# Attention scores on 32-row tiles in four PSUM banks, with shared banks elsewhere and work moved off VectorE

## The chip, the cores and the metric

One core of a Trainium2 chip runs the whole kernel. The metric is the device time of the kernel in microseconds (us), the median over several executions.

## The reference

One transformer block with adaptive layer norm. There are 128 sequences (B) of 32 tokens (N) with 128 features (D), 16 heads of 8 features each (H, HD) and a hidden layer of 512. All is float32.

```python
ada = (c @ W_ada + b_ada)[:, None, :]
shift1, scale1, gate1, shift2, scale2, gate2 = jnp.split(ada, 6, axis=-1)
h = _layernorm(x) * (1.0 + scale1) + shift1
Q, K, V = (h @ Wq + bq), (h @ Wk + bk), (h @ Wv + bv)   # each reshaped to B, N, 16, 8
scores = einsum('bqhd,bkhd->bhqk', Q, K) / sqrt(8)
attn_out = einsum('bhqk,bkhd->bqhd', softmax(scores), V).reshape(B, N, D) @ Wo + bo
x = x + gate1 * attn_out
h = _layernorm(x) * (1.0 + scale2) + shift2
return x + gate2 * (gelu(h @ W1 + b1) @ W2 + b2)
```

## The kernel before

The 4096 tokens are cut into 8 tiles of 512 tokens (`NS` = 8, `T` = 512); a tile holds 16 sequences, which are 4 groups of 4 sequences x 32 tokens on the 128 partitions. A "unit" u is one layer norm of one tile: units 0 to 7 are the first layer norm of tiles 0 to 7, units 8 to 15 the second. Each engine has its program written out by hand, one after the other in the file, and semaphores alone tie them together, so the order of the work on each engine is the order of its own text. After a setup, all engines run `attend(t)` for t = 1 to 7 (attention of pairs of groups n = 2t and 2t + 1, mixed with the projections of later tiles and the output projection of the tile before), and then `feed(t)`, the two feed-forward products.

The way of one unit: VectorE computes mean and variance (`bn_stats`, `bn_aggr` in `finish_stats`, and one small addition of epsilon, `var`, line 896). GpSimd takes the power -1/2 (`rstd_of`, line 273), subtracts the mean and multiplies (lines 299 and 305, `xn`). TensorE transposes (`xn_transposes`, line 402) into the PSUM bank `ps_x`. Then `h` is scaled: by VectorE straight from PSUM (`scale_h`, line 904), or, for the units in `COPIED` = (3, 4, 5), copied by ScalarE (`copy_h`, line 745) and multiplied by GpSimd (line 315). GpSimd adds the shift (line 317), ScalarE rounds to a high part (`high_of_h`, line 779) and GpSimd makes the low part (`low_of_h`, line 321). The projections are three products of high and low parts (`split_product`, lines 409 to 412).

The scores: the keys are spread ("expanded") so that one product of queries with a mostly zero key matrix gives the scores of several heads. With `RT` = 2, the 128 rows of features are cut in two row tiles of 64 rows, each with 8 heads (`HR`), and `kexp` holds 8 slots. `scores(n)` (line 454) issues 2 x 4 x 2 = 16 products of 64 rows x 32 columns of weights with 256 moving columns; each float32 product is two MATMUL records in the trace, so 32 for one n. They fill two banks (`ps_s`). VectorE then takes the maximum of each head (`max_of`, line 920) and subtracts it (`less`, line 927), ScalarE takes the exponential (`exps`, line 759), TensorE transposes it in two halves through the bank `ps_p` (`prob_transposes`, line 464), ScalarE copies each half out (`take_probT`, line 765), and `values(n)` (line 478) multiplies with the expanded values into `ps_o` (64 records of 32 weight columns and 36 moving columns). VectorE divides by the sums (`normalize_heads`, lines 941 and 945).

The output of the tile before goes through `ps_b`: `attn_transposes`, a copy by ScalarE (`take_attnT`), `out_project` (line 496), `gate1` on VectorE (line 955), `branch_transposes` (line 502), and `add_attention` on VectorE (line 974). The eight PSUM banks are thus `ps_s` (2), `ps_p`, `ps_o`, `ps_x`, `ps_k`, `ps_q` and `ps_b`.

In `attend(t)` TensorE issues: transposes of probabilities (n-1, first half), branch transposes (t-2), `xn` transposes (t+2), probabilities (n-1, second half), Q projection, `values(n-1)`, `scores(n+1)`, probabilities (n, first half), attention transposes (t-1), V projection, probabilities (n, second half), K projection (t+2), output projection (t-1), `values(n)`, `scores(n+2)`.

The rest that the change touches: the setup of `kexp` (`place_k`, `clear_k`), `kbias`, the bias of the output projection (`out_bias`), and `take_conditions`. At t = 6 GpSimd also makes the low parts of the feed-forward weights (`w_lo`, line 372), for which `up(0, 0)` in `attend(7)` waits.

## Time and profile before

| | us |
|---|---|
| time, median of 3 runs (160.42 to 162.34) | 160.56 |
| the profiled execution's own time | 160.12 |
| its span in the trace | 158.2 |
| TensorE busy | 144.0 (91%) |
| VectorE busy | 138.3 (87%) |
| ScalarE busy | 113.8 (72%) |
| GpSimd busy | 100.6 (64%) |

The span is the time from the first to the last recorded instruction; the own time is 1.9 us longer. Attention fills about 24 to 102 us of the span and the feed-forward part the rest. PE is TensorE, PEld its weight loads, DVE VectorE, ACT ScalarE, POOL GpSimd. The clock granted to TensorE was 0.997 of full over the span.

### The profile page before, as it was taken

How to read it: one execution, taken by the hardware profiler on the slowest of the kernel's cores; microseconds unless marked ns; L12 is line 12 of the kernel's file. 1: busy time of each engine (PE TensorE's matmuls, PEld its weight loads, DVE VectorE, ACT ScalarE, POOL GpSimd, SP SyncE). 2: the span in 40 equal slices, each digit the busy share in tenths (PEclk: the TensorE clock that was granted, in tenths of full speed). 3: DMA queues.
4: the chain of work that ended last, by engine and by line, in shares of the span. 5: the costliest groups of instructions: out<-in, count | busy, mean ns of one | idle time of the engine just before them, and what ended most of it. 6: DMA issues, size and time to landing. Idle time of an engine off the chain costs nothing.

```text
span 158.2 us, 5414 instructions
## 1 busy us (share of the span) xinstructions
PE 144.0 (91%) x2135; PEld 104.2 (66%) x2135; DVE 138.3 (87%) x316; ACT 113.8 (72%) x186; POOL 100.6 (64%) x104
## 2 busy tenths in 40 slices
PE   5967889798989899999999989799999999999992
PEld 5743366466757667676675746587788688878861
DVE  4997999689999899999999999899998996747863
ACT  1879766575695876757977358789597968688950
POOL 8689995573582690842907958979239798945100
PEclk9999999999999999999999999999999999999998
DMA  4950353263645465455445300000021020202213
GB/s 139 268 175 2 82 130 75 47 159 82 107 112 108 75 141 87 81 139 87 75 82 92 77 23 2 0 6 0 0 66 56 15 66 0 66 0 70 66 42 90
DMA packets 13542, 11.82 MB, mean 75 GB/s; under 512 B 1855, under 2 KB 11342, under 8 KB 13518
## 3 DMA queue, kind: packets, MB, share of 16 engines
q1 hardware_dynamic: 12158, 10.24, 29.5%
q10 hardware_dynamic: 1360, 1.25, 2.9%
q8 instruction: 17, 0.28, 0.8%
q14 instruction: 7, 0.06, 0.1%
HBM read 3.35 MB, written 2.10 MB: 34 GB/s over the span
## 4 chain that ended last, share of the span: by engine, by line
PE 46%; POOL 21%; DVE 12%; issue 9%; ACT 7%; DMA 2%; ACTq 2%; DVEq 0%
PE ps_p L464 6%; PE ps_s L454 6%; POOL hT L317 5%; PE ps_o L478 4%; POOL rstd L273 4%; POOL h_lo L321 3%; POOL xn L305 3%; DVE smax L920 3%; POOL xn L299 3%; PE ps_b L496 3%; ACT probT L765 2%; PE ps_k L412 2%; PE ps_p L518 2%; DMA x_sb<-in_x_dram 2%; PE ps_x L402 2%
## 5 line engine op out<-in xcount | busy, mean ns | idle before, releaser
L765 ACT ACTIVATE probT<-ps_p 128x512 f32<-128x512 f32 x32 | 19.1, 596 | 18.1 <-PE ps_p L464 18.1
L969 DVE TENSOR_TENSOR hid_lo<-hid,hid_hi 128x512 fp32r<-128x512 f32 x32 | 24.9, 782 | 7.7 <-ACT hid L791 7.6
L317 POOL TENSOR_TENSOR hT<-hT,adaT 128x512 f32<-128x512 f32 x15 | 17.4, 1159 | 20.8 <-DVE hT L904 20.6
L321 POOL TENSOR_TENSOR h_lo<-hT,h_hi 128x512 fp32r<-128x512 f32 x14 | 18.3, 1307 | 11.3 <-ACT h_hi L779 11.3
L464 PE MATMUL ps_p<-ident,prob 128*128 128x128 f32 x128 | 20.4, 282 | 2.9 <-ACT probT L765 2.9
L464 PEld LDWEIGHTS ps_p<-ident,prob 128*128 128x128 f32 x128 | 13.6, 140 | 12.4 <-issue 10.8
L920 DVE TENSOR_REDUCE smax<-ps_s 128x32 f32<-128x1024 f32 x16 | 19.5, 1218 | 2.3 <-PE ps_s L454 2.2
L454 PE MATMUL ps_s<-kexp,qT 64*32 64x256 f32 x512 | 18.1, 382 | 3.0 <-issue 1.2
L927 DVE TENSOR_TENSOR sdif<-ps_s,smax 128x1024 f32<-128x1024 f32 x16 | 19.6, 1222 | 0.5
L273 POOL TENSOR_TENSOR rstd<-var,minus_half 128x4 f32<-128x4 f32 (+1 forms) x17 | 18.1, 1062 | 0.8 <-DVE var L1003 0.4
L305 POOL TENSOR_TENSOR xn<-xn,rstd 128x512 f32<-128x512 f32 x15 | 17.0, 1135 | 1.1
L759 ACT ACTIVATE prob<-sdif 128x1024 f32<-128x1024 f32 x16 | 16.9, 1058 | 0.3 <-DVE sdif L927 0.3
L478 PEld LDWEIGHTS ps_o<-vexp,probT 128*32 128x32 f32 x1024 | 10.6, 109 | 8.9 <-issue 6.8
L299 POOL TENSOR_TENSOR xn<-x_sb,mv 128x512 f32<-128x512 f32 x15 | 16.3, 1087 | 0.0
L779 ACT ACTIVATE h_hi<-hT 128x512 fp32r<-128x512 f32 x14 | 8.9, 634 | 9.7 <-POOL hT L317 7.7
L884 DVE BATCH_NORM_STATS2 bn<-x_sb 128x6 f32<-128x128 f32 x64 | 14.0, 274 | 0.4 <-DMA x_sb<-in_x_dram 0.4
L454 PEld LDWEIGHTS ps_s<-kexp,qT 64*32 64x32 f32 x512 | 8.2, 106 | 7.0 <-issue 3.5
L478 PE MATMUL ps_o<-vexp,probT 128*32 128x36 f32 x1024 | 12.4, 199 | 0.0
L790 ACT ACTIVATE hid_hi<-ps_s,biasT 128x512 fp32r<-128x512 f32 x16 | 11.0, 689 | 0.9 <-PE ps_s L412 0.8
L791 ACT ACTIVATE hid<-ps_s,biasT 128x512 f32<-128x512 f32 x16 | 11.1, 692 | 0.0
L315 POOL TENSOR_TENSOR hT<-hT,adaT 128x512 f32<-128x512 f32 x3 | 3.2, 1053 | 9.8 <-ACT hT L745 9.8
L402 PE MATMUL ps_x<-ident,xn 128*128 128x128 f32 x60 | 9.0, 273 | 0.4 <-POOL xn L305 0.4
(170 smaller groups left out, 357.7 us busy)
## 6 DMA issues: line engine op xcount, KB each, us to landing
kexp<-kTm SPq DMA_DIRECT2D x49, 64.0 KB, 2.4
vexp<-vx SPq DMA_DIRECT2D x32, 72.0 KB, 2.4
x_sb<-in_x_dram SPq DMA_DIRECT2D x7, 256.0 KB, 4.3
out_dram<-x_sb SPq DMA_DIRECT2D x7, 256.0 KB, 2.3
w_sb<-in_L_cond_W_dram SPq DMA_DIRECT2D x2, 256.0 KB, 3.3
kexp<-kTm ACTq DMA_DIRECT2D x7, 64.0 KB, 2.6
x_sb<-in_x_dram SPq DMA_DIRECT2D x2, 128.0 KB, 2.8
wada_sb<-in_L_cond_W_ada_dram ACTq DMA_DIRECT2D x1, 256.0 KB, 4.4
```

Source lines behind the costliest of these rows:

```text
L273: pool.tensor_tensor(rstd[:, c], var[:, c], minus_half[:, 0:c.stop - c.start], ALU.pow).then_inc(rstd_ready, 1)
L299: pool.tensor_tensor(xn3, x3, along_features(mv[:, c, 0]), ALU.subtract).then_inc(xn_sub, 1)
L305: pool.tensor_tensor(xn3, xn3, along_features(rstd[:, c]), ALU.mult).then_inc(xn_ready, 1)
L317: pool.tensor_tensor(h, h, ada(SHIFT2 if u >= NS else SHIFT1, u % NS), ALU.add).then_inc(h_ready, 1)
L321: pool.tensor_tensor(h_lo[u % 2][:, :], hT[u % 2][:, :], h_hi[u % 2][:, :], ALU.subtract).then_inc(hlo_ready, 1)
L454: last = nc.tensor.matmul(ps_s[b * N:(b + 1) * N, o:o + HR * N], qT[p][rows, q], kexp[p][rows, :, q], start=True, stop=True)
L464: last = nc.tensor.transpose(ps_p[:, g * P:(g + 1) * P], prob[n % 2][:, o:o + P], ident[:, :])
L478: last = nc.tensor.matmul(ps_o[b * N:(b + 1) * N, o:o + Q4 * VW], probT[n % 2][:, j, g * P + b * N:g * P + (b + 1) * N], vexp[p][:, :, ((n ...
L765: nc.scalar.activation(probT[n % 2][:, j, :], ps_p[:, :], ACT.Copy).then_inc(probT_ready, 1)
L920: nc.vector.tensor_reduce(smax[n % 2][:, :], pair_heads(ps_s), axis=AX.X, op=ALU.max).then_inc(max_ready, 1)
L927: nc.vector.tensor_tensor(pair_heads(sdif[n % 2]), pair_heads(ps_s), smax[n % 2][:, :].unsqueeze(2).to_broadcast([P, 2 * H, N]), ALU.subtr ...
L969: nc.vector.tensor_tensor(hid_lo[:, c, :], hid[:, c, :], hid_hi[:, c, :], ALU.subtract).then_inc(hid_lo_ready, 1)
```

## The change

1. Scores. `RT` is 4: four row tiles of 32 rows, 4 heads each, so `kexp` has 4 slots instead of 8. `scores(n)` is 32 products of 32 rows x 32 columns of weights with 128 moving columns (64 records). Each row tile writes its own bank, so `ps_s` has four banks, half filled. Maximum and subtraction read the same 1024 elements over four banks. The setup places 4 slots instead of 8 for each half of tile 0 and clears fewer.
2. Banks. `ps_x` and `ps_b` are gone. Transposes of units 1 to 9 and of the attention output go into `ps_k` (unit 3: `ps_q`), the output projection into `ps_p`, the branch transposes into `ps_o`; later ones into two of the score banks. Each sharing adds waits (below).
3. VectorE. `scale_h` of units 6 to 9 becomes copy and multiplication (`COPIED` = 3 to 9), the addition of epsilon of units 5 to 15 goes to GpSimd, as do the two small `kbias` products; `out_bias` moves to the setup.
4. Order. ScalarE copies `h` between the two halves of the probabilities instead of behind them; VectorE does `add_attention` between the maximum and the subtraction instead of behind both; `take_conditions` comes earlier.

```diff
-    RT = 2
+    RT = 4
-        ps_s = pb("ps_s", 2)
+        ps_s = pb("ps_s", RT)
+        s_banks = [ps_s[:, r * T:(r + 1) * T] for r in range(RT)]
+        ps_ff = [ps_q[:, :], ps_k[:, :], s_banks[0], s_banks[1]]
+        late_x, late_b = s_banks[2], s_banks[3]
+        def x_bank(u):
+            return ps_q[:, :] if u == 3 else ps_k[:, :] if u < NS + 2 else late_x
+        def branch_bank(t):
+            return ps_o[:, :] if t < NS - 2 else late_b
+        def attn_bank(t):
+            return ps_k[:, :] if t < NS - 1 else late_b
+        def out_bank(t):
+            return ps_p[:, :] if t < NS - 1 else late_b
-        COPIED = (3, 4, 5)
-        K0_DVE = 3
+        COPIED = range(3, NS + 2)
+        K0_DVE = 1
# GpSimd, rstd_units
+                    if u > 4:
+                        pool.wait_ge(mv_ready, u + 2)
+                        pool.wait_ge(var_ready, u + 1)
+                        pool.tensor_scalar(var[:, c], mv[:, c, 1], EPS, None, ALU.add).then_inc(var_ready, 1)
# TensorE, xn_transposes, units 4 to 9
+                    pe.wait_ge(k_ready, min(u - 1, NS - 1))
+                    pe.wait_ge(attnT_ready, u - 3)
# TensorE, project_k
+                    pe.wait_ge(attnT_ready, t - 2)
# TensorE, prob_transposes
+                if n % 2 and j == 0 and n > 1:
+                    pe.wait_ge(z_ready, (n - 1) // 2)
# TensorE, values
+                if n % 2 and 1 < n < PAIRS - 1:
+                    pe.wait_ge(x2_ready, n // 2)
# TensorE, out_project
+                if t < NS - 1:
+                    pe.wait_ge(probT_ready, 4 * t + 6)
-                nc.tensor.matmul(ps_b[:, :], wo_sb[:, :], attnT[:, :], start=True, stop=True).then_inc(wo_ps, 1)
+                nc.tensor.matmul(out_bank(t), wo_sb[:, :], attnT[:, :], start=True, stop=True).then_inc(wo_ps, 1)
# ScalarE, attend
                 take_probT(n - 1, 0)
+                copy_h(t + 2)
                 take_probT(n - 1, 1)
-                if t + 2 in COPIED:
-                    copy_h(t + 2)
# VectorE, attend
-                less_max(n)
+                max_of(n)
                 if t > 1:
                     add_attention(t - 2)
-                if t + 2 not in COPIED:
-                    scale_h(t + 2)
+                less(n)
```

How the rows of VectorE stand in the second part of attention, from one maximum of an even n to the subtraction of the odd one (`smax` maximum, `sdif` subtraction, `x_sb` the attention branch added to x, `hT` the scaling of h, `rsum` and `attn` the division). Before:

```order
L920 TENSOR_REDUCE smax<-ps_s 128x32
L927 TENSOR_TENSOR sdif<-ps_s,smax 128x1024
L974 TENSOR_TENSOR x_sb<-ps_b,x_sb 128x512
L904 TENSOR_TENSOR hT<-ps_x,adaT 128x512
L884 BN_STATS bn<-x_sb 128x6 x2
L941 RECIPROCAL rsum<-ps_o 128x32
L945 TENSOR_TENSOR attn<-ps_o,rsum 128x256
```

The same place now:

```order
L967 TENSOR_REDUCE smax<-ps_s 128x32
L1021 TENSOR_TENSOR x_sb<-ps_o,x_sb 128x512
L974 TENSOR_TENSOR sdif<-ps_s,smax 128x1024
L930 BN_STATS bn<-x_sb 128x6 x2
L988 RECIPROCAL rsum<-ps_o 128x32
```

The scaling is gone, and the addition stands ahead of the subtraction.

ScalarE at the same place (`probT` copies of transposed probabilities, `prob` exponential, `qT` query copy). Before:

```order
L765 ACTIVATE probT<-ps_p 128x512 x2
L759 ACTIVATE prob<-sdif 128x1024
L750 ACTIVATE qT<-ps_q,biasT 128x512
L779 ACTIVATE h_hi<-hT 128x512
L765 ACTIVATE probT<-ps_p 128x512
```

And now:

```order
L815 ACTIVATE probT<-ps_p 128x512
L795 ACTIVATE hT<-ps_k 128x512
L815 ACTIVATE probT<-ps_p 128x512
L809 ACTIVATE prob<-sdif 128x1024
```

One copy of h stands between the two copies of probabilities.

## Rows read from the trace of the kernel before

**Rows 1.** Windows from even maximum to even maximum: length, PE, PEld, DVE, ACT, POOL busy, clock.
```profile
38.45:48.75 10.30, 9.55 (x227) 6.57 (x228) 9.81 (x22) 7.38 (x12) 6.42 (x6) 1.00 0.57 111
...
59.32:69.46 10.14, 10.14 (x233) 6.99 (x233) 9.94 (x23) 7.32 (x11) 5.37 (x5) 1.00 0.55 105
69.46:79.59 10.13, 10.13 (x233) 6.98 (x233) 9.93 (x22) 7.81 (x13) 5.37 (x5) 1.00 0.49 84
sum 41.14, PE 39.92 PEld 27.53 DVE 39.46 ACT 30.20 POOL 23.57; mean PE 9.98 PEld 6.88 DVE 9.87 ACT 7.55 POOL 5.89
```

**Rows 2.** Timeline of VectorE from 59.32 on: start us, duration us, instruction.
```profile
59.32 1.22 DVE L920 TENSOR_REDUCE smax<-ps_s 128x32 f32<-128x1024 f32 x1
60.57 1.22 DVE L927 TENSOR_TENSOR sdif<-ps_s,smax 128x1024 f32<-128x1024 f32 x1
61.71 0.68 DVE L974 TENSOR_TENSOR x_sb<-ps_b,x_sb 128x512 f32<-128x512 f32 x1
62.31 0.68 DVE L904 TENSOR_TENSOR hT<-ps_x,adaT 128x512 f32<-128x512 f32 x1
62.91 0.47 DVE L884 BATCH_NORM_STATS2 bn<-x_sb 128x6 f32<-128x128 f32 x2
...
67.93 0.24 DVE L896 TENSOR_SCALAR var<-mv 128x4 f32<-128x4 f32 x1
68.08 0.74 DVE L955 SCALAR_TENSOR_TENSOR zT<-ps_b,obias,adaT 128x512 f32<-128x512 f32 x1
68.74 0.34 DVE L941 RECIPROCAL rsum<-ps_o 128x32 f32<-128x32 f32 x1
```

**Rows 3.** Timeline of TensorE in the window from 59.32 to 69.46.
```profile
62.59 1.09 PE L454 MATMUL ps_s<-kexp,qT 64*32 64x256 f32 x32
63.62 0.66 PE L464 MATMUL ps_p<-ident,prob 128*128 128x128 f32 x4
...
65.42 0.63 PE L464 MATMUL ps_p<-ident,prob 128*128 128x128 f32 x4
...
66.59 1.02 PE L496 MATMUL ps_b<-attnT,wo_sb 128*128 128x512 f32 x2
67.54 0.77 PE L478 MATMUL ps_o<-vexp,probT 128*32 128x36 f32 x64
68.25 1.09 PE L454 MATMUL ps_s<-kexp,qT 64*32 64x256 f32 x32
```

**Rows 4.** Timeline of ScalarE, and one row of TensorE that waits for it.
```profile
54.56 0.58 ACT L765 ACTIVATE probT<-ps_p 128x512 f32<-128x512 f32 x1
...
61.83 1.06 ACT L759 ACTIVATE prob<-sdif 128x1024 f32<-128x1024 f32 x1
...
66.08 0.60 ACT L765 ACTIVATE probT<-ps_p 128x512 f32<-128x512 f32 x1 [0.32 <-PE ps_p L464]
...
55.29 0.63 PE L464 MATMUL ps_p<-ident,prob 128*128 128x128 f32 x4 [0.47 <-ACT probT L765]
```

**Rows 5.** Timeline of the setup and of attend(1), three engines.
```profile
15.57 1.13 PE L536 MATMUL ps_k<-hT,wk_sb 128*128 128x512 f32 x2 [0.62 <-POOL hT L317]
31.45 0.62 PE L454 MATMUL ps_s<-kexp,qT 64*32 64x256 f32 x2 [0.91 <-issue]
32.03 0.63 ACT L779 ACTIVATE h_hi<-hT 128x512 fp32r<-128x512 f32 x1 [2.06 <-issue]
32.10 1.23 DVE L920 TENSOR_REDUCE smax<-ps_s 128x32 f32<-128x1024 f32 x1 [1.66 <-PE ps_s L454]
```

**Rows 6.** Timeline of GpSimd in attend(6), and TensorE behind it.
```profile
89.49 2.50 POOL L372 TENSOR_TENSOR w_lo<-w_sb,w_hi 128x512 fp32r<-128x512 f32 x2
92.05 0.50 PE L409 MATMUL ps_k<-h_hi,w_lo 128*128 128x512 f32 x1 [0.79 <-POOL w_lo L372]
```

**Rows 7.** Timeline of TensorE late in the feed-forward part, and a small GpSimd operation.
```profile
140.89 0.50 PE L412 MATMUL ps_k<-h_lo,w_hi 128*128 128x512 f32 x1 [0.32 <-POOL h_lo L321]
18.60 0.22 POOL L353 TENSOR_SCALAR scale_bias<-biasT 128x1 f32<-128x1 f32 x1
```

More of the change, by code:

```diff
@@ L154, in groups_of, with by_row_tile, score_heads, head_stat @@
             return slice(t * SB, (t + 1) * SB)
-        def pair_heads(tile):
-            return tile[:, :].rearrange("p (h k) -> p h k", k=N)
+        def by_row_tile(tile):
+            return tile[:, :].rearrange("p (r h k) -> p r h k", r=RT, k=N)
+        def score_heads():
+            return ps_s[:, :].rearrange("p (r c) -> p r c", r=RT)[:, :, 0:2 * HR * N].rearrange(
+                "p r (h k) -> p r h k", k=N)
+        def head_stat(tile):
+            return tile[:, :].rearrange("p (r h) -> p r h", r=RT)
+        def x_bank(u):
[6 more added lines that the diff above has]
+            return ps_p[:, :] if t < NS - 1 else late_b
         SHIFT1, SCALE1, GATE1, SHIFT2, SCALE2, GATE2 = range(6)
@@ L399, in xn_transposes @@
                     pe.wait_ge(h_scaled, u - 1)
+                if u == 1:
+                    pe.wait_ge(k0_act, 2)
+                elif u == 2:
+                    pe.wait_ge(k_ready, 1)
+                elif u == 3:
+                    pe.wait_ge(ada_ready, 2)
+                elif u < NS + 2:
+                    pe.wait_ge(k_ready, min(u - 1, NS - 1))
+                    pe.wait_ge(attnT_ready, u - 3)
                 for j in range(SB):
                     c = slice(j * P, (j + 1) * P)
-                    last = nc.tensor.transpose(ps_x[:, c], xn[u % 2][:, c], ident[:, :])
+                    last = nc.tensor.transpose(x_bank(u)[:, c], xn[u % 2][:, c], ident[:, :])
                 last.then_inc(xnT_ps, 1)
@@ L583, in _ @@
             xn_transposes(1)
-            product(ps_b[:, 0:HALF], wq_sb, hT[0][:, SECOND], q0_ps)
+            product(ps_p[:, 0:HALF], wq_sb, hT[0][:, SECOND], q0_ps)
             pe.wait_ge(wv_ready, 1)
@@ L587, in _ @@
             product(ps_o[:, :], wv_sb, hT[0][:, :], v_ps)
+            pe.wait_ge(wo_in, 16)
+            nc.tensor.matmul(ps_q[:, 0:1], wo_sb[:, :], biasT[:, V_B:V_B + 1], start=True, stop=True).then_inc(obias_ps, 1)
             pe.wait_ge(h_ready, 1)
@@ L591, in _ @@
             scores(1)
+            pe.wait_ge(obias_ready, 1)
             product(ps_q[:, :], wq_sb, hT[1][:, :], q_ps)
-            pe.wait_ge(k_ready, 1)
-            product(ps_k[:, :], wv_sb, hT[1][:, :], v_ps)
+            pe.wait_ge(vx_ready, 1)
+            product(ps_o[:, :], wv_sb, hT[1][:, :], v_ps)
             prob_transposes(0, 0)
@@ L604, in _ @@
             values(0)
-            def out_bias():
-                pe.wait_ge(wo_in, 16)
-                pe.wait_ge(ada_ready, 2)
-                nc.tensor.matmul(ps_b[:, 0:1], wo_sb[:, :], biasT[:, V_B:V_B + 1],
-                                 start=True, stop=True).then_inc(obias_ps, 1)
             def attend(t):
@@ L620, in attend @@
                     project_k(2)
-                    out_bias()
                 if t + 1 < NS:
@@ L689, in _ @@
             down(NS - 1, 3)
-            for i, bank in enumerate((ps_b, ps_x)):
+            for i, bank in enumerate((late_b, late_x)):
                 pe.wait_ge(z2_ready, NS + i)
@@ L816, in _ @@
             act.wait_ge(q0_ps, 2)
-            early_q(qT[0][:, SECOND], ps_b[:, 0:HALF])
-            clear_k(slice(6, 8))
+            early_q(qT[0][:, SECOND], ps_p[:, 0:HALF])
             mask_k(1)
             exps(0)
-            act.wait_ge(kexp_zero, 5)
+            act.wait_ge(kexp_zero, 2)
             act.wait_ge(k_ready, 1)
@@ L894, in finish_stats @@
                 last.then_inc(mv_ready, 1)
-                dve.wait_ge(mv_ready, u + 2)
-                nc.vector.tensor_scalar(var[:, c], mv[:, c, 1], EPS, None, ALU.add).then_inc(var_ready, 1)
+                if u < 5:
+                    dve.wait_ge(mv_ready, u + 2)
+                    nc.vector.tensor_scalar(var[:, c], mv[:, c, 1], EPS, None, ALU.add).then_inc(var_ready, 1)
             def scale_h(u):
@@ L912, in v_blocks @@
                     dve.wait_ge(vexp_in[t % 2], vexp_count(t - 2))
-                bank = (ps_o, ps_k)[t] if t < 2 else ps_q
+                bank = ps_o if t < 2 else ps_q
                 nc.vector.transpose(vx[t % 2][:, :, :, 0:HD], bank[:, :]).then_inc(vx_ready, 1)
@@ L973, in add_attention @@
                 dve.wait_ge(zT_ps, t + 1)
[L974 removed]
+                nc.vector.tensor_tensor(tokens(t), branch_bank(t), tokens(t), ALU.add).then_inc(x2_ready, 1)
             def add_feed(t):
                 dve.wait_ge(z2T_ps, t + 1)
[L978 removed]
+                nc.vector.tensor_tensor(tokens(t), late_b, tokens(t), ALU.add).then_inc(y_ready, 1)
             def stats_in(t):
@@ L1059, in _ @@
             v_blocks(0)
+            dve.wait_ge(biasT_ready, 2)
+            dve.wait_ge(obias_ps, 1)
+            nc.vector.tensor_tensor(obias[:, :], ps_q[:, 0:1], biasT[:, O_B:O_B + 1], ALU.add).then_inc(obias_ready, 1)
             less(0)
@@ L1067, in _ @@
             finish_stats(4)
-            def out_bias():
-                dve.wait_ge(biasT_ready, 2)
-                dve.wait_ge(obias_ps, 1)
-                nc.vector.tensor_tensor(obias[:, :], ps_b[:, 0:1], biasT[:, O_B:O_B + 1],
-                                        ALU.add).then_inc(obias_ready, 1)
             def mask_k2():
@@ L1097, in attend @@
                 normalize_heads(n - 1)
-                if t == 1:
-                    out_bias()
                 less_max(n + 1)
@@ L1157, in _ @@
                                                biasT[:, F2_B:F2_B + 1], gate, ALU.add, ALU.mult).then_inc(z2_ready, 1)
-            for i, (bank, c) in enumerate(((ps_b, FIRST), (ps_x, SECOND))):
+            for i, (bank, c) in enumerate(((late_b, FIRST), (late_x, SECOND))):
                 dve.wait_ge(z2T_ps, NS + i)
```

88 lines of the change are left out of this document (46 added, 42 removed).

## The prediction

> **What bounds the kernel now.** I read first the table of busy time by window, cut from one maximum of an even n to the next [rows 1]. From 38.45 to 79.59 us the attention runs in four periods of 10.30, 10.57, 10.14 and 10.13 us, 41.14 together. In the period from 59.32 to 69.46, TensorE is busy for all of its 10.14 us and VectorE for 9.94. ScalarE has 7.32 and GpSimd 5.37. So two engines are full at once: an engine that is relieved alone would give nothing, and the change relieves both. The reader is to see next, in the timelines of that period [rows 2 to 4], that the starts on VectorE and on TensorE follow each other without a pause, and therefore that the difference of two starts is what an operation costs there. Last come the places outside the steady periods: the setup and `attend(1)` [rows 5], the weights on GpSimd [rows 6] and the feed-forward part [rows 7].
>
> **The relief on VectorE.** `scale_h` takes 0.60 us from start to start (62.31 to 62.91), `var` 0.15 (67.93 to 68.08) [rows 2]. The VectorE period would be 10.14 - 0.75 = 9.39 us. Maximum and subtraction still read 1024 elements each, so I leave them at 1.22 us. That they now cross four banks is not in any row; I bound it by -0.1 and +0.1 us for both and take 0.
>
> **The relief on TensorE.** One `scores` takes 62.59 to 63.62 = 1.03 us for 32 records of 256 columns, and `values` 67.54 to 68.25 = 0.71 us for 64 records of 36 columns [rows 3]. The new `scores` has 64 records of 128 columns: as many as `values`, twice as many as before at half the length. A row for it does not exist. If 16 tiles work side by side as 8 did, it takes 1.03 / 2 = 0.51 us; at the rate at which `values` issues, 0.71; if each record costs what one of `scores` costs now, 64 x 1.03 / 32 = 2.06 us. I take 0.62, between the two ends near to each other, since weights and count are those of `values`, and keep 0.51 and 2.06. Two `scores` per period then save 0.8 us, and the TensorE period would be 9.3 us.
>
> The row of `values` shows 64 records in 0.71 us, 11 ns each, so what a short matmul costs by itself is hidden behind the others there [rows 3]. The Trainium skill speaks against the change here: "TensorEngine Tiling (Array Packing)", under Performance Considerations, says that each matmul has an overhead of about 60 cycles and that a factor should not be taken from a dimension that is already small. Taken one behind the other that would be an estimate of 64 x 25 ns = 1.6 us for a `scores`, and a slower kernel; by the row it is not paid one behind the other.
>
> **What is late next.** With both throughputs near 9.4 us, a chain over engines decides, and two edits lengthen it: `add_attention` stands ahead of the subtraction, and the shared bank `ps_p` makes `out_project` wait for the copy of the second half of the probabilities. From the start of an even maximum, all by [rows 2 to 4]:
> - maximum 1.25 (59.32 to 60.57), addition 0.60 (61.71 to 62.31), subtraction 1.22: the scores are ready at 3.07. Before, at 2.47.
> - exponential 0.04 later (61.79 to 61.83), lasting 1.06: 4.17. ScalarE to TensorE costs 0.15 (54.56 + 0.58 = 55.14 to 55.29): the first transposes of n start at 4.32. Before they started at 63.62 - 59.32 = 4.30, there because TensorE had just finished `scores`. The shorter `scores(n+1)`, from 3.27 (62.59) to 3.9, gains nothing: this chain ends later. It has 0.4 us of room.
> - first to second half of the transposes 1.80 (63.62 to 65.42), 6.12; the copy starts 0.66 later and lasts 0.60 (66.08), plus 0.15: `out_project` at 7.53. Before it started at 66.59 - 59.32 = 7.27, without waiting for the copy.
> - output product 1.02, hand-over 0.05, `gate1` 0.66 (68.08 to 68.74), division 0.72 (68.74 to 69.46): the next maximum at 9.98.
> - beside it TensorE: `values` and `scores` start 0.95 and 1.66 after `out_project` (66.59, 67.54, 68.25), so the scores end at 7.53 + 1.66 + 0.62 = 9.81, ahead of it.
> The 1.80 holds some 0.1 us of waiting, and I take 9.9 us per period. Four periods: 39.6 instead of 41.14, 1.54 saved. The two long periods gain most: they have the copy of h already, which now stands one place earlier on ScalarE.
>
> **The other waits of the shared banks.** The transposes of n+1 wait for `gate1`; it ends at 9.26, and TensorE is free at 9.81: hidden, by 0.5 us. `values(n-1)` waits for the addition, over at 1.85, and starts at 3.27 - 0.71 = 2.56: hidden. It holds back `scores(n+1)` on TensorE, and through it nothing before 4.3. The bank `ps_k` passes keys, attention output and `xn` to each other; each of these copies is on ScalarE ahead of the next user by its own order, and I count 0. If a cover is missing, each costs one hand-over of 0.15 us.
>
> **ScalarE and GpSimd.** A copy of h costs ScalarE about as much as one of probabilities, 0.60 us [rows 4]: 7.32 + 0.6 = 7.9 of 9.9 us. GpSimd gets a multiplication and `var`. In the first window, which has a multiplication, it is busy 6.42 us, in the one from 59.32 it is busy 5.37 [rows 1]: 1.05 for the multiplication. For `var` the nearest row is a one-column operation of 0.22 us [rows 7]; with its wait I take 0.25, bounded by 0.15 (what VectorE needs, rows 2) and 0.5. GpSimd then has 6.7 of 9.9 us, without deciding.
>
> **Setup and `attend(1)`.** Fewer slots to place save ScalarE and VectorE work, but the keys of tile 1 wait for GpSimd's `hT` at 15.57 [rows 5], whose line of work keeps its length. I count 0. In `attend(1)` VectorE waits 1.66 us, until 32.10, for a `scores` in which TensorE paused for 0.91 "issue"; ScalarE starts `h_hi` at 32.03, behind the sending of three DMAs, which the change leaves alone [rows 5]. With the shorter `scores` and `out_bias` gone, VectorE can go on up to 1.7 us earlier, and `h_hi` decides. In the period above `h_hi` stands at about 4.75 (4.17 and a query copy of 0.6), 5.2 before the next maximum. So the maximum of the next tile comes at 32.03 + 5.2 = 37.2 instead of 38.45: 1.25 saved. The bounds are 0 (the pause stays and moves) and 1.7.
>
> **The weights.** `w_lo` ends at 91.99, which is 12.40 us after the maximum at 79.59, and TensorE waits for it [rows 1, 6]. It is behind one more `var`: 0.25 lost, and what `attend(6)` saves elsewhere is lost with it, which is why only four periods count. Behind it one `scores` is on the path: 0.40 saved.
>
> **Feed-forward part.** TensorE is the bound, but at 140.89 it waits 0.32 us for `h_lo` of GpSimd [rows 7]. Two `var` (units 14 and 15) stand in that line of GpSimd: 2 x 0.25 = 0.50 lost. Bounds 0 and 1.0.
>
> **Sum.** -1.54 - 1.25 + 0.25 - 0.40 + 0.50 = -2.44 us. The profiled execution took 160.12 us; it would take 157.68. The median shown is 160.56, 0.44 more, so I predict 158.1 us.
>
> **Rivals.**
> - Throughput decides, and the chain gives way (hand-overs overlap more than I add up). VectorE's 9.39 us per period: 4 x 9.39 = 37.56, 3.58 saved, no loss in the feed-forward part: -3.58 - 1.25 + 0.25 - 0.40 = -4.98, 155.6 us. For it: VectorE has 9.94 of 10.14 us busy [rows 1]. Against: the exponential and `out_project` cannot start earlier than their inputs.
> - The waits eat it, the change does not do what it says: periods stay at 10.14 to 10.57, the pause of `attend(1)` comes elsewhere: -0.40 + 0.75 = +0.35, 160.9 us. For it: TensorE has 16 x 32 = 512 records more to fetch and has shown a pause called issue [rows 5]; four banks hand over what six did.
> - Slower: a record of 128 columns issues at half the rate of one of `values`, so `scores` takes 1.42 us [rows 3]. The first one ends at 3.27 + 1.42 = 4.7, holding up the transposes by 0.4, the second adds its own: 4.7 + 3.21 + 1.66 + 1.42 = 11.0 us per period, and 4 x 11.0 - 41.14 = 2.9 more. With `attend(1)` at -0.1, `scores` late +0.4 and the +0.75 of GpSimd, 164.5 us. It decides from about 0.95 us for a `scores`. The rule of the skill named above would be of this kind.
>
> **Chances.** My forecast 0.46, throughput 0.28, waits 0.16, slower 0.10. A measurement of this kernel can tell about 2% from no change, so 157.35 us is the edge of faster; the forecast's own range, 156.9 to 159.5, has about a quarter below it. Faster 0.28 + 0.12 = 0.40, same 0.50, slower 0.10. The range is 155.3 to 161.2: it takes in the throughput case and the waits, and leaves out the slower one.
>
> **What would show it.** `scores` from start to start at 0.5 to 0.7 us; periods from maximum to maximum near 9.9; TensorE waiting about 0.4 us for `prob` ahead of the first transposes of even n, and for `probT` ahead of `out_project`; VectorE waiting some 0.5 us ahead of `gate1`; the wait for `w_lo` grown above 0.79; the wait for `h_lo` late in the feed-forward part near 0.8. I am wrong if the period is at 9.4 or above 10.1, if `scores` takes over 0.9, or if the setup itself moves by more than 0.5 us.

## The result, and the profile after

The changed kernel takes 168.26 us (median of four runs) against 160.49 us for the kernel before on the same chip, a ratio of 1.050 with an interval of 1.046 to 1.053. It is slower by 5%, and 158.1 us with 155.3 to 161.2 us was predicted. Its profiled execution took 167.15 us with a span of 165.2 us, against 160.12 and 158.2 us before: 7.0 us more in either. Some executions of a kernel are longer than its others by 1.5% or more; the ratios here and below leave these out, the medians do not.

From the page of the changed kernel: engines, the records of instructions fetched, the chain that ended last, and two groups.
```profile
PE 146.8 (89%) x2647; PEld 109.3 (66%) x2647; DVE 132.6 (80%) x297; ACT 112.1 (68%) x182; POOL 108.3 (66%) x120
...
q8 instruction: 21, 0.34, 0.9%
...
PE 61%; POOL 16%; issue 9%; DVE 6%; ACT 4%; DMA 1%; SPq 1%; POOLq 0%
...
L967 DVE TENSOR_REDUCE smax<-ps_s 128x32 f32<-128x1024 f32 x16 | 19.6, 1223 | 9.7 <-PE ps_s L495 9.2
...
L495 PE MATMUL ps_s<-kexp,qT 32*32 32x128 f32 x1024 | 19.0, 278 | 6.2 <-issue 5.3
```
TensorE has 2647 matmuls in place of 2135, the 512 that the doubled `scores` adds, and as many more weight loads. The queue of instructions moved 21 packets; on the page of the kernel before it stands with 17:
```profile
q8 instruction: 17, 0.28, 0.8%
```
VectorE, which had been full, now waits 9.7 us for scores, and ahead of `scores` stands a wait that no semaphore explains: 5.3 us of "issue".

The windows of the changed kernel from one even maximum to the next, as in [rows 1]:
```profile
39.28:49.69 10.41, 10.33 (x296) 7.58 (x295) 9.33 (x19) 7.85 (x12) 6.73 (x7) 1.00 0.54 101
49.69:59.88 10.19, 10.12 (x296) 7.55 (x297) 9.32 (x19) 7.74 (x12) 6.69 (x7) 1.00 0.52 104
59.88:72.75 12.87, 10.91 (x296) 7.59 (x297) 9.52 (x19) 7.85 (x12) 6.67 (x7) 1.00 0.48 94
72.75:83.02 10.27, 10.19 (x296) 7.62 (x297) 9.48 (x19) 8.53 (x14) 6.69 (x7) 1.00 0.48 82
83.02:93.31 10.29, 9.48 (x292) 7.11 (x292) 9.47 (x19) 6.78 (x11) 7.01 (x8) 1.00 0.46 78
```
Four of five periods last 10.2 to 10.4 us, as long as before; VectorE did fall, from 9.9 to 9.3-9.5 us busy. One period lasts 12.87 us. TensorE's timeline shows what is in it:
```profile
58.77 1.07 PE L495 MATMUL ps_s<-kexp,qT 32*32 32x128 f32 x64
59.77 0.66 PE L509 MATMUL ps_p<-ident,prob 128*128 128x128 f32 x4
...
62.78 0.78 PE L527 MATMUL ps_o<-vexp,probT 128*32 128x36 f32 x64
63.50 0.94 PE L495 MATMUL ps_s<-kexp,qT 32*32 32x128 f32 x49
65.29 0.45 PE L495 MATMUL ps_s<-kexp,qT 32*32 32x128 f32 x15 [0.85 <-issue]
...
70.40 0.47 PE L495 MATMUL ps_s<-kexp,qT 32*32 32x128 f32 x25
71.86 0.85 PE L495 MATMUL ps_s<-kexp,qT 32*32 32x128 f32 x39 [0.98 <-issue]
```
Two things are to be seen. A whole `scores` takes 58.77 to 59.77 = 1.00 us, where it took 1.03 [rows 3]: half the columns per matmul and twice the tiles gave nothing. And twice it is cut in two by a pause, after 49 and after 25 of its 64 matmuls. VectorE stands still for it:
```profile
61.11 0.69 DVE L1021 TENSOR_TENSOR x_sb<-ps_o,x_sb 128x512 f32<-128x512 f32 x1
61.72 1.21 DVE L974 TENSOR_TENSOR sdif<-ps_s,smax 128x1024 f32<-128x1024 f32 x1
...
65.83 1.23 DVE L967 TENSOR_REDUCE smax<-ps_s 128x32 f32<-128x1024 f32 x1 [1.39 <-PE ps_s L495]
```
There are six such pauses, 6.7 us in all (at 31.78, 38.62, 65.29, 71.86, 94.70 and 100.20; 0.85 to 1.42 us each), and two in the kernel before, 1.3 us together, the one at 31.45 [rows 5] and one at 38.72. I counted TensorE's recorded instructions in the order of their starts: weight loads, matmuls and, with them, the semaphore and drain instructions between them (178 in the changed kernel, 157 before). The six pauses stand ahead of numbers 962, 1218, 2754, 3010, 4290 and 4546, to within one, as some start together, and all of these are 194 + 256 k. Without these the numbers have no common step. An instruction packet of the queue holds 16,384 bytes, 256 times 64.

Two times belong to each pause: when the block ahead of it began, and when the packet started that brings the next one (both from the trace, in us):

| block ahead began | packet started | pause ended |
|---|---|---|
| 27.95 | 29.37 | 31.78 |
| 31.78 | 36.20 | 38.62 |
| 60.74 | 62.92 | 65.29 |
| 65.29 | 69.55 | 71.86 |
| 91.51 | 91.77 | 94.70 |
| 94.67 | 97.52 | 100.20 |

The pause ends 2.3 to 2.9 us after its packet started; over the pauses at such borders in all runs it is 2.2 to 3.0. But the packet starts at no fixed time in the block ahead, here 0.3 to 4.4 us after its first instruction. Where less work than that is left of the block when the packet starts, TensorE stands still.

The difference of the two spans, cut at corresponding places (first maximum of `attend(1)`, the next even one, the sixth even one, the last transposes of probabilities, at 101.63 and 107.59 us, end):

| stretch | before | after | more | pauses in it, before / after |
|---|---|---|---|---|
| to the first maximum | 32.10 | 32.22 | 0.12 | 0.91 / 1.31 |
| `attend(1)` | 6.35 | 7.06 | 0.71 | 0 / 0.93 |
| five periods | 51.28 | 54.03 | 2.75 | 0.41 / 1.84 |
| last tile | 11.90 | 14.28 | 2.38 | 0 / 2.62 |
| feed-forward part | 56.57 | 57.61 | 1.04 | 0 / 0 |

### The profile page after: what moved, and what is told of

Its sections match the earlier page's. It is cut to its first block, busy times and chain, and to the rows that moved or that the text cites. A ratio compares the mean times of both kernels' runs of the same rounds, so it can differ in the third digit from the quotient of the medians.

```text
span 165.2 us, 6464 instructions
## 1 busy us (share of the span) xinstructions
PE 146.8 (89%) x2647; PEld 109.3 (66%) x2647; DVE 132.6 (80%) x297; ACT 112.1 (68%) x182; POOL 108.3 (66%) x120
## 2 busy tenths in 40 slices
DMA packets 13546, 11.89 MB, mean 72 GB/s; under 512 B 1855, under 2 KB 11342, under 8 KB 13518
## 3 DMA queue, kind: packets, MB, share of 16 engines
q10 hardware_dynamic: 1360, 1.25, 2.7%
## 4 chain that ended last, share of the span: by engine, by line
PE 61%; POOL 16%; issue 9%; DVE 6%; ACT 4%; DMA 1%; SPq 1%; POOLq 0%
PE ps_s L495 10%; PE ps_p L509 10%; PE ps_o L527 7%; PE ps_p L548 4%; POOL h_lo L346 3%; POOL hT L342 3%; POOL xn L329 3%; POOL xn L323 3%; PE ps_q L450 2%; PE ps_q L447 2%; PE ps_q L448 2%; PE ps_k L440 2%; POOL rstd L293 2%; PE ps_o L556 2%; PE ps_k L541 2%
## 5 line engine op out<-in xcount | busy, mean ns | idle before, releaser
L1016 DVE TENSOR_TENSOR hid_lo<-hid,hid_hi 128x512 fp32r<-128x512 f32 x32 | 26.0, 818 | 7.7 <-ACT hid L841 7.7
L495 PE MATMUL ps_s<-kexp,qT 32*32 32x128 f32 x1024 | 19.0, 278 | 6.2 <-issue 5.3
L342 POOL TENSOR_TENSOR hT<-hT,adaT 128x512 f32<-128x512 f32 x15 | 17.4, 1159 | 8.4 <-DVE hT L951 7.9
L339 POOL TENSOR_TENSOR hT<-hT,adaT 128x512 f32<-128x512 f32 x7 | 7.4, 1052 | 19.2 <-ACT hT L795 19.2
L495 PEld LDWEIGHTS ps_s<-kexp,qT 32*32 32x32 f32 x1024 | 12.4, 103 | 10.3 <-issue 8.8
L293 POOL TENSOR_TENSOR rstd<-var,minus_half 128x4 f32<-128x4 f32 (+1 forms) x17 | 17.6, 1034 | 2.0 <-DVE var L1050 1.0
L329 POOL TENSOR_TENSOR xn<-xn,rstd 128x512 f32<-128x512 f32 x15 | 16.3, 1085 | 1.1
L527 PEld LDWEIGHTS ps_o<-vexp,probT 128*32 128x32 f32 x1024 | 10.6, 109 | 8.7 <-issue 6.0
L773 ACT ACTIVATE kTm<-ps_k,kbias,kmask 128x512 f32<-128x512 f32 x12 | 8.6, 775 | 2.1 <-PE ps_k L590 2.1
```

The lines of the kernel that those rows point to most:

```text
L293: pool.tensor_tensor(rstd[:, c], var[:, c], minus_half[:, 0:c.stop - c.start], ALU.pow).then_inc(rstd_ready, 1)
L329: pool.tensor_tensor(xn3, xn3, along_features(rstd[:, c]), ALU.mult).then_inc(xn_ready, 1)
L342: pool.tensor_tensor(h, h, ada(SHIFT2 if u >= NS else SHIFT1, u % NS), ALU.add).then_inc(h_ready, 1)
L495: last = nc.tensor.matmul(ps_s[b * N:(b + 1) * N, o:o + HR * N], qT[p][rows, q], kexp[p][rows, :, q], start=True, stop=True)
L527: last = nc.tensor.matmul(ps_o[b * N:(b + 1) * N, o:o + Q4 * VW], probT[n % 2][:, j, g * P + b * N:g * P + (b + 1) * N], vexp[p][:, :, ((n ...
L1016: nc.vector.tensor_tensor(hid_lo[:, c, :], hid[:, c, :], hid_hi[:, c, :], ALU.subtract).then_inc(hid_lo_ready, 1)
```

## The experiments

Theory A: TensorE's instructions come in blocks of 256, a block takes a fixed time to be supplied, and 512 + 512 more instructions, most of them in dense stretches, make it run dry. Theory B: the pauses belong to the tiles of 32 rows or to the four banks. All ratios below are to the kernel before, run beside.

### Tiles of 64 rows again, all else kept

```diff
-    RT = 4
+    RT = 2
-        late_x, late_b = s_banks[2], s_banks[3]
+        late_x, late_b = pb("ps_x")[:, :], pb("ps_b")[:, :]
...
```


> The changed kernel with its scores back on two row tiles of 64 rows (32 records of 256 columns, two banks, eight slots of keys, unit 1 transposed into its own bank); all other parts of the change stay (shared banks, copies on ScalarE, variance on GpSimd, order). Theory A, the scores on 32-row tiles cost the time (512 more records run TensorE out of its instructions, and the product is no faster): the pauses called issue fall from 6.7 us to about 1.5, the clean period stays at 10.2 to 10.3 us, and the time is 160.5 to 162. Theory B, the shared banks and the longer chain cost the time: it stays above 165.

161.32 us, ratio 1.008 (1.004 to 1.011). Of the loss of 7.8 us, 6.8 go with the tiles. No pause called issue is left; the rest of the change gains nothing either.

### More instructions on the old tiles

```diff
+                for j in range(2):
+                    for b in range(Q4):
+                        for r in range(RT):
...
+                            last = nc.tensor.matmul(ps_s[b * N:(b + 1) * N, o:o + N], qT[p][rows, q],
+                                                    kexp[p][rows, 0, q], start=True, stop=True)
                 last.then_inc(s_ps, 1)
```


> The kernel before, with 32 further products of 32 columns behind each scores on the same tiles (they write again what stands there), so that a scores has 64 records as in the changed kernel while the tiles keep their 64 rows. Theory A (the pauses called issue come from the number of records that TensorE has to fetch in a short time): pauses at every 256th record of TensorE inside values and scores, some 4 to 7 us in all against 1.3 in the kernel before, and 17 + 4 = 21 instruction packets; with 0.1 to 0.4 us for the further products of each scores, 165 to 170 us. Theory B (the pauses belong to the tiles of 32 rows or to the four banks): the pauses stay at about 1.3 us and the time rises only by the products themselves, 161 to 164 us.

168.20 us, ratio 1.049 (1.044 to 1.053): the kernel before, with its tiles, banks and order, becomes as slow as the changed one when it gets as many instructions. The waits of TensorE between 30 and 110 us:
```profile
PE ps_s L454 <- issue: 3.2, 4, 1.2
PE ps_s L462 <- issue: 2.1, 4, 1.0
...
PE ps_x L402 <- issue: 0.8, 1, 0.8
```
These are 6.1 us, again at 194 + 256 k. A `scores` now lasts 1.36 us (54.63 to 55.99) in place of 1.03, so the further products have a price of their own too. It is small where no pause stands. The two periods without one:
```profile
51.36:62.09 10.73, 10.71 (x296) 7.98 (x295) 9.55 (x20) 7.69 (x12) 6.42 (x6) 1.00 0.53 97
86.58:96.75 10.17, 10.00 (x293) 7.79 (x292) 9.96 (x21) 6.10 (x10) 5.59 (x6) 1.00 0.45 76
```
The same two took 10.57 and 10.14 us before. The other three grew from 30.57 to 36.73 us together.

### Fewer instructions on the new tiles

```diff
-                for j in range(2):
+                for j in range(2 if n < 2 else 1):
```


> The changed kernel, but from the third scores on only the first half of its products is issued (32 records of 128 columns in place of 64; the other half of the scores keeps stale values; every other engine does what it did). TensorE has 448 records fewer, about as many in all as in the kernel before. Theory A: the pauses fall from 6.7 to 0 to 2.5 us in all, a scores lasts 0.45 to 0.6 us, and by the chain over the engines a period lasts 9.7 to 10.0 us: 159 to 162 us. Theory B: the pauses stay within 1 us of 6.7, and the time is 164 to 167 us.

159.3 us, ratio 0.991 (0.988 to 0.995). The kernel leaves out half of each later `scores`; tiles of 32 rows and four banks stay, VectorE and ScalarE do all that they did, and the loss is gone. Its profiled execution took 161.73 us and had three pauses around 61 to 75 us, 3.4 us in all and more than the 2.5 that I had allowed. Two clean periods and a `scores` of 32 matmuls:
```profile
37.46:47.20 9.74, 9.24 (x234) 6.46 (x231) 9.24 (x20) 7.69 (x12) 6.38 (x7) 1.00 0.55 104
47.20:57.09 9.89, 9.43 (x233) 6.59 (x232) 9.25 (x20) 7.69 (x12) 6.96 (x8) 1.00 0.51 100
...
46.36 0.50 PE L495 MATMUL ps_s<-kexp,qT 32*32 32x128 f32 x32
46.79 0.44 PE L509 MATMUL ps_p<-ident,prob 128*128 128x128 f32 x2
```
With a `scores` of 0.43 us the periods are the 9.9 us of my chain, and TensorE waits 0.42 and 0.37 us for `prob` ahead of the transposes of even n, where I had said 0.4.

### The supply measured by itself

```diff
                 last.then_inc(z2T_ps, 1)
+            for i in range(320):
+                r, b = i % 4, i // 4 % 4
+                rows = slice(r * N, (r + 1) * N)
+                nc.tensor.matmul(ps_ff[r][b * N:(b + 1) * N, 0:N], ident[rows, 0:N], ident[rows, 0:N],
+                                 start=True, stop=True)
```


> The kernel before with 320 small products (1280 records of TensorE: 640 weight loads and 640 matmuls of 32 columns, on 16 tiles of 32x32) behind its last transposes, where nothing waits for TensorE. It measures the supply of records by itself. Theory A (a block of 256 records takes 2.3 to 2.9 us from the start of its fetch, and less than that if nothing holds TensorE): the records come in bursts with a pause of 0.5 to 1.5 us at each 256th, in five blocks 2.3 to 2.9 us apart. Theory B (the issue itself is what takes the time): no pauses, evenly 1.8 us or more per 256 records. The span grows by 10 to 14 us by A, as the tail starts 1 to 3 us before the last result.

174.64 us. The timeline of TensorE behind the work, its rows that have a pause, and the windows between them:
```profile
162.56 0.22 PE L703 MATMUL ps_s<-ident 32*32 32x32 f32 x2 [2.26 <-issue]
166.01 0.26 PE L703 MATMUL ps_s<-ident 32*32 32x32 f32 x2 [2.17 <-issue]
169.47 0.26 PE L703 MATMUL ps_s<-ident 32*32 32x32 f32 x2 [1.91 <-issue]
172.92 0.26 PE L703 MATMUL ps_s<-ident 32*32 32x32 f32 x2 [1.91 <-issue]
...
162.56:166.01 3.45, 1.29 (x128) 1.17 (x128) 0.00 (x0) 0.00 (x0) 0.00 (x0) 0.86 0.02 5
166.01:169.47 3.46, 1.54 (x129) 1.41 (x129) 0.00 (x0) 0.00 (x0) 0.00 (x0) 0.50 0.02 5
169.47:172.92 3.45, 1.54 (x128) 1.40 (x128) 0.00 (x0) 0.00 (x0) 0.00 (x0) 0.50 0.02 5
```
This is the plainest view of the limit. 128 matmuls and 128 weight loads are issued, then nothing comes; a block follows a block after 3.45 us, while the DMA engines are nearly idle. It is so in the window in which the granted clock fell from 1.00 (2.4 GHz) to 0.50 (1.2 GHz), with 0.86 on the mean, and in the two at 0.50. The packet starts 1.04 to 1.09 us after the first instruction of the block ahead of it, and the block that it brings starts 2.4 us after that. I expected 2.3 to 2.9 us for a block, which is the second of the two parts alone. In the changed kernel the same 2.3 to 2.4 us lie between the start of a packet and the end of the pause in four of six cases (2.7 and 2.9 in the others), and `values` and `scores` issue 256 instructions in 58.07 to 59.77 us, 1.70 us. Before the change they were 192 in the same time. What differs is the first part. Used up at once, a block has its successor's packet 1.1 us after its start; in the attention it took up to 4.4 us. So the mean rate is not what fails there: from 38.62 to 94.67 us the changed kernel used twelve blocks, one in 4.7 us, and the blocks that began at 58.15 and 60.74 us, whose packets had started early, are 2.60 us apart without a pause. What starts a packet stays open.

### The borders moved

```diff
             scores(0)
+            for _ in range(40):
+                nc.tensor.matmul(ps_q[0:32, HALF:HALF + 4], ident[0:32, 0:32], ident[0:32, 0:4], start=True, stop=True)
```
These are 160 instructions; the second kernel has `range(16)`, that is 64.

> The changed kernel with 40 tiny products (32 x 32 weights, 4 columns, 160 records) where TensorE idles 1.1 us in the setup. Nothing reads them. Theory A, pauses stand at every 256th record when the records behind the last such border are used up in under about 2.4 us: the borders move 160 records, so the pauses move off 30.5, 37.7, 64.4, 70.9, 93.3 and 99.0 us to other places (near 41, 47, 71 and 74 us by the records' times), 3.8 us in all instead of 6.7, and the time falls by 1.5 to 3 us though work is added. Theory B, the pauses belong to the operation or to other engines' waits at these places: they stay in place, and the time is the same or 0.5 us longer.

> The changed kernel with 16 dummy products (64 records) in its setup, so that every 256th record falls 64 records earlier in the attention. Theory A: the pauses stand at the shifted borders; where a border falls into a stretch with waits (projections, transposes of probabilities) it costs nothing, where it falls behind a values and scores without a wait it costs 0.8 to 1.4 us; the sum stays between 3 and 8 us and the time between 165 and 171 us. Theory B: the pauses stay at the operations where they are in the changed kernel, and the time at 168.

171.20 us (ratio 1.066) and 168.96 us (1.052). Each pause of either stands at the moved borders, which theory B does not allow. The second is as expected, with pauses of 7.9 us in all. The first expectation missed the places and the sign: its pauses were at 46.7, 53.8, 59.4, 78.3, 82.5 and 89.4 us, 7.2 us in all, and it was slower. Its first maximum of `attend(1)` came at 33.19 us, 1.0 later, behind a stretch of the setup at 1.2 GHz:
```profile
14.86:18.26 3.40, 3.40 (x8) 1.79 (x7) 2.73 (x5) 0.47 (x1) 2.59 (x3) 0.50 0.00 0
```
From which border a pause comes depends on how late the packet starts, and I cannot compute that ahead.

### Order inside scores, and spacing

```diff
-                    for b in range(Q4):
-                        for r in range(RT):
+                    for r in range(RT):
+                        for b in range(Q4):
```


> The changed kernel with the loops over row tiles and column groups exchanged inside scores: four products of one row tile and its bank after each other instead of going round the banks. Theory C, the second half of a scores is slow because weights of all 16 tiles are loaded anew in that order: the length of one scores (1.00 us start to start) changes by over 0.1 us, to 0.8 or to 1.3. Theory A of the records alone: it stays within 0.05 us, and the time within 0.5%.

169.71 us (1.055). The starts of the matmuls of a `scores` were spread over 0.80 us as in the changed kernel: the order of the tiles is not what makes the new one 1.00 us long. By the ratios, 1.055 against 1.050, the time rose by 0.5%, as much as the expectation had allowed.

```diff
-                if t + 1 < NS:
-                    project_q(t + 1)
...
                 values(n - 1)
+                if t + 1 < NS:
+                    project_q(t + 1)
                 scores(n + 1)
```


> The changed kernel with the three products of project_q moved between values(n-1) and scores(n+1), so that the 256 dense records of the first half of a period are cut in two by 0.7 us of long products. Values then waits some 0.3 to 0.6 us for the copy of probabilities that project_q covered. Theory A: a border that falls into this values and scores costs at most 0.5 us in place of 0.8 to 1.4; the pauses sum to 3 to 5 us in place of 6.7, and the waits give back 2 to 3: 165 to 169 us. Theory B (the pauses don't depend on how dense the records come): they stay, and the time is 170 to 172 us.

172.34 us (1.072). `values` then waited 3.5 us in all for probabilities and 6.7 us of issue stayed. The moved products did not cure it: a miss for theory A's sum, and worse than the time that I had given theory B.

### The addition ahead of the subtraction

```diff
-                max_of(n)
-                if t > 1:
-                    add_attention(t - 2)
-                less(n)
+                less_max(n)
+                if t > 1:
+                    add_attention(t - 2)
```


> The changed kernel with the attention branch added behind the subtraction on VectorE, as before the change, so that the scores' subtraction ends 0.60 us earlier. By the chain of the prediction the exponential and the first transposes of even n then come earlier, as far as TensorE is free for them: with scores at 1.0 us TensorE is free at 4.3, so at most 0.1 us per period is won, under 1 us in all. If the place of the addition costs what was lost, the time falls by 3 us or more.

> All parts of the change except the tiles of 32 rows, and the addition behind the subtraction again as before the change. Theory A (VectorE and the chain over maximum, addition, subtraction and exponential both near the bound once the tiles are back at 64 rows): the exponential starts 0.6 us earlier in every even n, the periods become 0.1 to 0.4 us shorter than with the addition ahead, 159.0 to 161.0 us against 161.3 there. Rival (TensorE alone is the bound with scores of 1.03 us): nothing moves, 161 to 161.6 us.

172.43 us (1.075), and on 64 rows 167.25 us (1.035) against 161.32 us (1.008) with the addition ahead. Both expectations were wrong in sign. TensorE in the second of the two, from 38 to 98 us:
```profile
PE ps_o L528 <- DVE x_sb L1024: 3.2, 5, 0.8
```
`values(n-1)` writes the bank `ps_o` that the addition reads. With the shared bank the early addition is no gain but a condition: put back, it holds TensorE up in each period. Five periods took 54.66 us in the profiled execution, against 51.54 with the addition ahead. Another 2.5 us of the difference are in `attend(1)`, which has no addition: TensorE waited 2.35 us there for a copy of probabilities and then ran for a stretch at 1.2 GHz. Why that wait grew stays open. The profiled execution on 32 rows had lower-clock stretches too, so of its 172.43 us only the 2.4 us of waits for `x_sb` are shown to be the addition's.

### Single parts on the kernel before

```diff
-        COPIED = (3, 4, 5)
+        COPIED = range(3, NS + 2)
```


> As the last one, but var stays on VectorE. Theory A: within 0.5 us of the last one; with the 0.25 us per var that I counted on GpSimd in the feed-forward part it is 0 to 0.5 us better there, 159.0 to 160.8 us. Rival (VectorE the bound): 0.15 us per period worse than the last one.

> The kernel before with two of the three steps given away and nothing else: h of units 6 to 9 copied by ScalarE and scaled by GpSimd, and var from unit 5 on by GpSimd. Banks, tiles, and the place of the addition stay. Theory A (TensorE at 64 rows needs 10.1 us per period and the chain no more than that): only what VectorE held up goes, 0 to 0.4 us per period, less 0.5 in the feed-forward part: 159.0 to 161.0 us. Rival (VectorE with 9.94 of 10.14 us was the bound, as the chain goes through it): 1 to 2.5 us faster, 157.5 to 159 us.

Copies alone: 161.53 us (1.005, 1.002 to 1.008). Copies and `var` on GpSimd: 163.19 us (1.015, 1.011 to 1.018). Neither gains, and both expectations were missed. With the copies all periods are 10.5 to 10.6 us, where those without a copy had been 10.13. From the timelines of ScalarE and TensorE, copies alone:
```profile
61.54 0.59 ACT L746 ACTIVATE hT<-ps_x 128x512 f32<-128x512 f32 x1
...
64.42 0.63 ACT L780 ACTIVATE h_hi<-hT 128x512 fp32r<-128x512 f32 x1 [0.77 <-POOL hT L318]
64.96 0.58 ACT L766 ACTIVATE probT<-ps_p 128x512 f32<-128x512 f32 x1
...
65.68 0.63 PE L465 MATMUL ps_p<-ident,prob 128*128 128x128 f32 x4 [0.40 <-ACT probT L766]
```
GpSimd does two operations on `hT` behind the copy, 1.05 us each, and ScalarE waits 0.77 us for them at `h_hi`. It waited 0.69 us in the kernel before too, but there `h_hi` started 4.83 us behind the even maximum and here 5.28; the copy of the probabilities is queued behind it, and TensorE now waits for that. GpSimd is far from full, but it stands in a line with ScalarE's queue.

`var` on GpSimd, in the changed kernel in the attention and in the feed-forward part:
```profile
79.23 0.23 POOL L302 TENSOR_SCALAR var<-mv 128x4 f32<-128x4 f32 x1
79.55 1.04 POOL L293 TENSOR_TENSOR rstd<-var,minus_half 128x4 f32<-128x4 f32 x1
...
111.82 0.66 POOL L302 TENSOR_SCALAR var<-mv 128x4 f32<-128x4 f32 x1
```
0.23 us and a gap of 0.09 in one place, 0.66 in the other. In the kernel with copies and `var` the long ones are at 107.77 and 112.13, while VectorE is at `hid_lo` (107.62, 1.52 us for two, and 111.82, 0.89 us), which reads two tiles of the on-chip memory. The Trainium skill, "GPSIMD Engine Reference", section Specifications, says that GpSimd shares its interfaces to that memory with VectorE and that it contends with VectorE's instructions that have two inputs there; the trace agrees. From the last transposes of probabilities to the end the kernels with `var` on GpSimd need 57.6 us (changed kernel, tiles of 64 rows, copies and `var`), those with it on VectorE 56.5 to 56.6 (before, copies alone, early copy): 1.0 us. The kernel with copies and `var` lost as much again in its last tile, 12.91 us against 11.89 with the copies alone.

### var back on VectorE, and the copy of h

```diff
...
-                    if u > 4:
-                        ...
-                        pool.tensor_scalar(var[:, c], mv[:, c, 1], EPS, None, ALU.add).then_inc(var_ready, 1)
...
```


> The changed kernel with tiles of 64 rows and with var back on VectorE (banks shared, addition ahead of the subtraction and copies of h stay). Theory A (var on GpSimd lengthens GpSimd's line of rstd, weights and low parts): 0.25 to 1.0 us less than the 161.3 us with var on GpSimd, 160.3 to 161.1 us, with the waits for w_lo and for h_lo 0.25 us shorter each. Rival (VectorE is short of time and needs it gone): 161.3 us or more.

The lines shown are those of GpSimd, in the kernel with tiles of 64 rows. 161.71 us (1.006, 1.003 to 1.009), not different from 161.32: theory A was missed. The feed-forward part was 0.4 us shorter (57.16), not 1.0, and two periods of the attention took 10.9 us in place of 10.3. Which of VectorE's waits made these two long stays open.

```diff
-                take_probT(n - 1, 1)
                 if t + 2 in COPIED:
                     copy_h(t + 2)
+                take_probT(n - 1, 1)
```


> The kernel before with one edit: ScalarE copies h (units 3 to 5) one place earlier, ahead of the second half of the probabilities instead of behind it. Theory A (GpSimd's multiplication and addition on h after the copy, then h_hi, hold back ScalarE's later copies, so a copy costs a period 0.45 us at its old place and about 0.2 at the early one): the periods that have a copy fall from 10.6 to 10.3 us, 159.6 to 160.3 us. Rival (the period is TensorE's own): no difference, 160.3 to 160.7 us.

> The kernel before with no copy of h at all: VectorE scales every h. Theory A (the copy and GpSimd's longer line for h cost more than VectorE gains): the periods of tiles 2 and 3 fall from 10.57 and 10.30 to the 10.13 of the later ones, while the first tiles, where VectorE is behind, may lose up to 0.6 us: 159.6 to 160.6 us. Rival (VectorE is the bound): 0.6 us more for each of the three h, 161.5 to 162.5 us.

The first edit stands alone on the kernel before; the second one is `COPIED = ()`. Early copy: ratio 0.992 (0.987 to 0.996), its profiled execution 158.93 us. No copy: 0.993 (0.989 to 0.997), profiled 160.46 us. Both beat the kernel before by under 1%, and these are the only versions with the full computation that beat both kernels. The medians are 160.38 and 160.37 us beside 160.88 for the kernel before. The periods did not fall as the two expectations had it. With the early copy the two that have a copy took 10.77 and 9.51 us, in place of 10.30 and 10.57; without any copy the first three took 10.12, 10.31 and 10.49. With the early copy the sixth even maximum is at 88.57 in place of 89.73; the next wait for `w_lo` grew from 0.79 to 1.1 us and took 0.3 of it back.

## Why the prediction was wrong

The forecast was wrong in sign and outside its range. By its own steps:

- **The relief on TensorE** failed. I took 0.62 us for a `scores` from the row of `values`; it took 1.00, against 1.03 before. 1.00 lay inside my bounds of 0.51 and 2.06. Half of it, 32 matmuls, takes 0.43 us, near what the row of `values` would have; the second half adds 0.57, with a gap of 0.1 to 0.2 us ahead of it, and there many matmuls start 17 ns apart in place of 7. Which resource makes the second half slow stays open; the order of the tiles is not it. Of the two readings I had weighed, the overhead of the Trainium skill ("TensorEngine Tiling (Array Packing)", Performance Considerations), taken one by one, an estimate of 1.6 us, is not what happens either: 64 matmuls took 1.00 us.
- **The step that decided the sign** was none of the sum. In the second rival I wrote that TensorE "has 512 records more to fetch and has shown a pause called issue", and priced it at nothing. It was 1024 instructions (each matmul comes with its weight load), four blocks more, and the pauses went from 1.3 to 6.7 us. 5.4 of the 7.0 us are these. What failed is the price of nothing for the fetch: a packet that starts late leaves TensorE without instructions for 0.85 to 1.42 us each time, and more instructions in the dense stretches let more borders fall there. The row was there [rows 5]: 0.91 us in the middle of a dense stretch, released by nothing. I moved it about as a property of `attend(1)` and did not ask what would become of it with a third more instructions in the same time.
- **The chain over the engines** held where no pause stands. With 1.00 us in the place of 0.62 its branch on TensorE gives 7.53 + 1.66 + 1.00 = 10.19 us, and the clean periods have 10.2 to 10.4; with 0.43 us 9.74 and 9.89 were measured against my 9.9. The slower rival's point, from about 0.95 us on a `scores` decides, fits this as well, but its own `scores` of 1.42 us was not, and its periods of 11.0 us did not come.
- **`attend(1)`** was to give 1.25 us and gave none. Even without pauses, on tiles of 64 rows, its maximum came at 31.29 and the next at 38.48, against 32.10 and 38.45: TensorE then waited 1.23 us at 34.14 for the copy of the probabilities. In the changed kernel the second of the two came at 39.28, 0.83 later than before, outside my bounds: two pauses stand ahead of it. Only with half of the `scores` left out did it come at 37.46, 0.99 earlier, so this term too hung on the 0.62 us.
- **ScalarE and GpSimd**: "without deciding" held, but not for the reason that I gave. I compared GpSimd's busy time with the period, 6.7 of 9.9 us, and it is 6.7. On the kernel before, the same copies made the periods 0.4 us longer, with GpSimd no fuller, by the line that ScalarE's queue waits in. In the changed kernel the copy comes one place earlier, and ScalarE does not wait for `hT` in any of the five periods (`h_hi` at 64.53 starts without a wait).
- **`var`** was right in the attention (0.25 taken, 0.32 from start to start) and mis-sized in the feed-forward part: 0.50 taken, and 1.0 measured on the kernel before, my upper bound. There are four of them there, not two, and each lasts 0.66 us beside `hid_lo`. On the changed kernel with tiles of 64 rows, `var` put back gave only 0.4 of it; what makes up the rest there stays open.
- **The other waits of the shared banks** were hidden, as said, in the order that the change gives; `out_project` waited once, 0.8 us, for the copy of probabilities. The setup stayed, as said: keys of tile 1 at 15.73 us for 15.57 [rows 5]. The wait for `w_lo` vanished behind the pause of 1.42 us.

The chance of 0.10 for slower was too small. Four of the terms rested on one unmeasured figure, and the one sign in the trace of a resource that the change loads more was left without a price.

## What to carry to other kernels

Count instructions, not only busy time: here TensorE got 256 at a time, and a block could start 2.2 to 3.0 us after its packet did. A stretch that uses up the rest of a block faster than that, with small tiles and short matmuls, can pause at the block's border, though the blocks in it come more slowly on the mean than the 3.45 us that back-to-back supply took. A wait called "issue" in the middle of a group can be that limit showing itself, so give it a price before doubling the number of matmuls. An engine with idle time can still be late: look at what is queued behind what it feeds.

## What was not expected of the hardware

- The 3.45 us per block were the same in the window in which the granted clock fell from 1.00 to 0.50 and behind it.
- In the attention the packet with the next block started anywhere from 0.3 to 4.4 us into the block ahead of a pause, so the number of instructions alone does not tell where a pause comes.
- Two of the kernels with pauses, the one with the other order of tiles and the one with the addition behind the subtraction on 32 rows, had a stretch at 1.2 GHz in the middle of the attention. In the one with the other order of tiles a pause of 1.50 us ended at 96.4 us, and then, in windows before and after it:
```profile
93.00:96.40 3.40, 1.93 (x129) 1.45 (x129) 2.88 (x6) 0.00 (x0) 3.32 (x4) 1.00 0.32 70
97.00:100.40 3.40, 3.40 (x16) 2.99 (x14) 2.21 (x4) 2.03 (x4) 1.13 (x2) 0.50 0.02 6
```
A lower clock behind a pause costs time again. That the pause caused it was not tested: the kernel on 64 rows with the late addition, without any pause of this kind, had such a stretch from 36.2 us on, behind a wait of 2.35 us for a copy, and the changed kernel had none behind its pause of 1.42 us. Nor does it explain all differences: the kernel with the moved Q projection (172.34 us) ran its whole attention at 1.00.
- Sixteen tiles of 32x32 matmuls side by side were not faster than eight of 64x32 with twice the columns: 1.00 against 1.03 us for the same scores.
